# Pacing an interleaved projection stage by a running credit instead of one step per call

## The diff under test

`s1_drive` no longer emits one step per call. Every call adds S1_RATE to a credit (`s1_ctr[0]`), also a call that then returns because of `s1_max`; steps are emitted while their number (`s1_ctr[1]`) is below the credit plus 24. With 8 tiles and 32 chunks, S1_RATE is 1.3 x 744 / 1312 = 0.737. The argument `n` is not used any more, so `s1_drive(12)` counts as one call. The steps themselves, `s1_max` and `s1_finish` stay as they are.

```diff
     s1_q = [(ti, s1_gen(ti)) for ti in range(NT1)]
     s1_max = [1]
+    s1_ctr = [0.0, 0]
+    S1_RATE = 1.3 * (NT1 * 93.0) / max(NCH * 41.0, 1.0)
+
     def s1_drive(n=1):
-        while n > 0 and s1_q:
+        s1_ctr[0] += S1_RATE
+        while s1_ctr[1] < s1_ctr[0] + 24 and s1_q:
             if s1_q[0][0] > s1_max[0]:
                 return
             try:
                 next(s1_q[0][1])
-                n -= 1
+                s1_ctr[1] += 1
             except StopIteration:
                 s1_q.pop(0)
```

## The program it belongs to

```python
qkv = silu(causal_depthwise_conv(x @ W_qkv, conv_w))   # q, k, v: 16 heads of 128
a, bb, gate = split(x @ W_ab, [16, 32])
beta = 2 * sigmoid(bb);  g = -exp(A_log) * softplus(a + dt_bias)
q = l2norm(q) * 128**-0.5;  k = l2norm(k)
def step(S, t):                       # scan over tokens
    S = S * exp(g_t)
    S = S + outer(k_t, (v_t - k_t @ S) * beta_t)
    return S, q_t @ S
o = rmsnorm(o * silu(gate)) * o_norm_w
x = layernorm(x + o @ W_o)
x = layernorm(x + ternary(ffn_w) @ absmax_int8(x) + bias)
```

## Where the time went without the edit

| | us |
|---|---|
| median of 13 runs | 10968.31 (10907.87 to 11077.45) |
| profiled execution, its own time | 10950.57 |
| profiled execution, span of the slowest core (core 4) | 10949.0 |
| PE busy | 6486.4 (59%) |
| DVE busy | 4514.0 (41%) |
| ACT busy | 2635.2 (24%) |
| POOL busy | 1299.5 (12%) |

### One profiled run, no edit

The page is one execution under the profiler, slowest core; times in us unless marked ns, Lnnn a source line. Parts: engine busy times, 40 slices in busy tenths (PEclk is TensorE's granted clock), DMA queues, the critical chain, the costliest instruction groups (busy, mean ns, idle before and its releaser), DMA issues.

```text
span 10949.0 us, 120128 instructions; the slowest of 8 cores (10846.2 to 10949.0 us)
## 1 busy us (share of the span) xinstructions
PE 6486.4 (59%) x36760; PEld 3670.1 (34%) x37123; DVE 4514.0 (41%) x11377; ACT 2635.2 (24%) x4496; POOL 1299.5 (12%) x1708
## 2 busy tenths in 40 slices
PE   6567674466557755685458545754545543277776
PEld 2334433333333433343234323432323321133333
DVE  2023333543343334342544354435454455244454
ACT  1122232223222222222223222322222221111111
POOL 2122120022002200120012001200000001400000
PEclk9777796788667765676679667965565665588888
DMA  8666473066106620472038203720000002411221
GB/s 99 79 81 82 58 92 53 13 79 82 32 11 73 83 35 13 56 87 40 20 49 94 41 19 49 92 40 20 11 18 13 11 15 98 139 58 58 63 63 50
DMA packets 1177121, 593.57 MB, mean 54 GB/s; under 512 B 903328, under 2 KB 1135104, under 8 KB 1163952
## 3 DMA queue, kind: packets, MB, share of 16 engines
q0 software_dynamic: 992448, 372.09, 28.5%
q1 hardware_dynamic: 184048, 213.76, 6.8%
HBM read 751.80 MB, written 126.35 MB: 80 GB/s over the span
## 4 chain that ended last, share of the span: by engine, by line
PE 44%; DMA 15%; DVE 15%; issue 8%; ACT 8%; another core or an unknown queue 5%; DVEq 4%; ACTq 1%; POOL 0%; PEldq 0%; SPq 0%; POOLq 0%; PEld 0%
PE pCH L133 11%; PE ps_q L133 10%; PE ps_s L133 10%; DMA wabb<-w_ab 6%; DMA wqb<-w_qkv 5%; PE psA L133 4%; PE psB L133 4%; PE pSQ L133 3%; DVEq L92 3%; DMA ghb<-gH_d 2%; ACT expd L176 1%; ACT nbar L142 1%; DVEq L106 1%; ACT L176 1%
## 5 line engine op out<-in xcount | busy, mean ns | idle before, releaser
L133 PE MATMUL pCH<-wchn,nbar 128*128 128x256 bf16 x3072 | 697.7, 315 | 578.7 <-DVE nbar L141 322.5
L133 PE MATMUL ps_s<-xf,wqb 128*128 128x512 bf16 x2986 | 801.5, 427 | 124.9 <-DMA wqb<-w_qkv 86.9
L133 PE MATMUL ps_q<-xf,wqb 128*128 128x512 bf16 x2946 | 777.1, 420 | 147.2 <-DMA wqb<-w_qkv 71.4
L141 DVE CAST wchn<-pCH 128x512 bf16<-128x512 f32 x768 | 508.9, 687 | 529.6 <-PE pCH L133 517.3
L133 PE MATMUL pCH<-wchn,ident_b 128*128 128x256 bf16 x3072 | 706.1, 318 | 0.0
L133 PE MATMUL ps_q<-wabb,xf 128*128 128x256 bf16 x2048 | 365.7, 355 | 551.2 <-DMA wabb<-w_ab 549.9
L141 DVE COPY tails<-qpre 128x3 bf16<-128x3 bf16 x384 | 73.4, 191 | 1428.7 <-ACT qpre L176 1426.5
L141 DVE CAST ntok<-pSQ 128x512 bf16<-128x512 f32 x384 | 265.4, 691 | 940.5 <-PE pSQ L133 937.3
L128 POOL DMA_DIRECT2D wqb<-w_qkv x384 | 443.1, 1154 | 1767.1 <-PE ps_s L133 862.3
L133 PEld LDWEIGHTS pCH<-wchn,nbar 128*128 128x128 bf16 x3072 | 296.2, 108 | 770.4 <-issue 699.2
L142 ACT ACTIVATE wchn<-pCH 128x512 bf16<-128x512 f32 x768 | 430.8, 597 | 299.4 <-PE pCH L133 298.2
(11 more groups left out here) (189 smaller groups left out, 12031.2 us busy)
## 6 DMA issues: line engine op xcount, KB each, us to landing
wqb<-w_qkv POOLq DMA_DIRECT2D x384, 512.0 KB, 7.2
wabb<-w_ab POOLq DMA_DIRECT2D x64, 1024.0 KB, 9.5
qkc_s<-sq_out POOLq DMA_DIRECT2D x384, 128.0 KB, 5.9
fw<-ffn_w SPq DMA_DIRECT2D x32, 1024.0 KB, 5.0
xin<-x SPq DMA_DIRECT2D x32, 1024.0 KB, 4.8
y<-outb SPq DMA_DIRECT2D x32, 1024.0 KB, 5.1
xb<-x POOLq DMA_DIRECT2D x128, 128.0 KB, 3.9
sg_s<-sgate SPq DMA_DIRECT2D x256, 64.0 KB, 1.6
```

Source lines behind the costliest of these rows:

```text
L133: t.matmul(d, l, r, start=a, stop=b), deps,
L141: return self._emit(e, (lambda v, d=dst, s=src: v.tensor_copy(d, s)) if e == "dve" else (lambda s_, d=dst, s=src: s_.activation(d, s, AF.C ...
```

## Expected

PE's in-order queue, on the path to the barrier, was taken as the bound. Four whole tiles at 724 us, plus 66 and 25, gave 10968 + 815 = 11783 us; predicted 11780, 8 in 10 between 11590 and 12020.

## Measured

Run time went up by 7.9%.

The changed kernel takes 11798.48 us (median of 11 runs, 11723.43 to 11909.47); the kernel before, run beside it again, takes 10953.49 us (48 runs). The ratio is 1.0787, 95% interval 1.0747 to 1.0826: slower by 845 us. Some executions, whatever the kernel, are slower by some per cent at a lower granted clock of TensorE; the ratios compare the others alone, so they can differ a little from the quotient of two medians, and one of the two runs of the changed kernel without weight loads (11474.77 us) is left out for it.

A forecast was written before the change was run, and what follows sets the result against it.

The forecast's parts named there:

- Credit and bursts: In s1_drive: credit grows while s1_max blocks, so tiles 4 to 7 come whole and lose their overlap, 724 us.
- Price of a whole tile: Projection tile on PE's queue: 502 us whole, from tile 0 without start-up waits, against 321 us interleaved.
- The beginning: Tile 3's 34 steps in one call: 66 us; the first call's 25 steps instead of 12: 25 us.
- The spreading worth nothing: Tiles 1 to 3: 0.74 instead of 1 step per call gains nothing, work added per step being the same.
- The other side: Rival: sparser tiles 1 to 3 hide more, whole tiles cost at most 321 us; near 10900 us, chance of faster 0.03.

## Review

### Why the prediction was right

The prediction said slower, 11780 us in a range of 11590 to 12020; the kernel took 11798.48, ratio 1.0787 (1.0747 to 1.0826). The main cause is that the credit grows while the next tile is held back, so that the program emits tiles 4 to 7 of the projection whole, in one call each, and in-order queues then run them with nothing of the recurrence beside them: 185 us for each of the four tiles, 740 of the 845 us lost.

- *Credit and bursts.* The prediction counted 34 steps of tile 3 in one call and then four tiles of 93. The trace shows the four: chunk 8 took 709 us where a chunk without projection takes 192, and the next three 192 to 201. This is shown to be the cause from both sides. When the credit was stopped while the tile was held back, and the pacing else kept, the kernel took 10931 us, ratio 0.9946 (0.9891 to 1.0001). When the kernel before was given the four whole tiles and nothing else of the change, it took 11790 us, ratio 1.0777 (1.0673 to 1.088). Its traced last chunk comes 762 us later than in the kernel before, against 848 us in the changed kernel; in it the chunks in which the changed kernel has the 34 steps of tile 3 took 86 us less.
- *Price of a whole tile.* It was taken as the time of tile 0, which runs alone in both kernels, without its start-up waits, 502 us, less 321 us for an interleaved tile: 181 us. Measured over eight cores: 1293 - 1108 = 185 us. The difference was better than its terms, which is in part luck. With 191 us for a chunk alone, an interleaved tile adds 1108 - 4 x 191 = 344 us and a whole one 1293 - 4 x 191 = 529; both terms were some 25 us low, and this cancels.
- *The beginning.* 66 us were forecast for the 34 steps of tile 3 in one call and 25 for the larger first call; chunk 7 ended 97 us later. The sum came out, its terms did not. Chunk 3 ended at 2194 us against 2196 before: tiles 1 and 2 are done by then in both kernels, so the 13 steps that the first call brings forward are moved and not added, and no cost of them is seen. The four chunks with the 34 steps took 98 us longer and not 66 (82 in the pair of traces without the weight loads of tiles 4 to 7). The count of 34/93 gave every step the same price, but the first steps of a tile are mostly the column blocks, which cost more; this reason is argued and was not tested alone.
- *The spreading worth nothing.* With 0.74 instead of 1 step per call and no bursts, a stretch of four chunks with a tile took 1103 us against 1108. The cores of one kernel differ by more than that.
- *The other side.* It wanted the whole tiles to cost no more than interleaved ones through a higher clock. In the tile alone the granted clock was indeed 0.83, but the four chunks of the recurrence, now alone, ran at 0.61, and over the stretch it was 0.70 against 0.72 (core 1). PE was busy longer, not less: 32 us over eight cores.

What a whole tile loses was open in the prediction, which said that each job fills the other's gaps. The traces of all eight cores divide the 185 us: 89 are waits of the recurrence's matmuls, nearly all for DVE and ACT (303 to 392 us), 47 are waits for weights (79 to 126), 32 are PE's busy time and 17 the rest. The waits for weights are easy to see and are not the main loss. With the weight loads of tiles 4 to 7 left out of both kernels, whole and interleaved stretches were still 153 us apart (1167 and 1014 us), so the loads carry some 32 of the 185 us; 86 of the 153 were again the recurrence's waits and 29 PE's busy time. The recurrence's waits are short, 1 to 2 us for many of them, and grow by their number: on one core PE waited for one tile of the recurrence, nbar, 60 times in an interleaved stretch of four chunks and 96 times in one with a whole tile. PE's longer busy time, for the same matmuls, goes with a lower granted clock (mean 0.69 against 0.71).

The Trainium skill, in Perfetto Trace Analysis, section Optimization Strategy, says that a kernel with several regimes, whose most-contended engine changes over time, may gain from interleaving them. The traces here agree, with the price of taking it away: 185 us for a tile that takes 518 us by itself (core 1).

### What to carry to other kernels

Where a program interleaves two jobs by emission order, follow a pacing rule call by call against the gates that hold a job back: a credit that grows while the job is blocked turns into a burst at the release, and the burst runs alone in every in-order queue. Price it from a stretch of the trace where one job already runs alone, such as its first tile, less what an interleaved tile adds to the period, and take both from the same cores. Do not price a part of a tile by its share of the steps when the steps differ. Stop the credit while the gate is shut, or spend it in small steps; how evenly the steps then lie mattered little here.

### What the runs showed of the hardware that was not expected

The same work, a whole tile of one program, took 377 us on a core and 434 us on the same core two tiles later, and nearly all of the difference goes with the granted clock. These are windows of the changed kernel without the weight loads, where PE waits for little in a tile: on core 0 its first and third whole tile, and on core 4 the third.

```profile
3439.00:3816.00 377.00, 288.76 (x1612) 149.95 (x1609) 65.75 (x331) 79.07 (x154) 45.49 (x65) 0.92 0.14 29
5712.00:6146.00 434.00, 340.21 (x1628) 165.47 (x1627) 69.84 (x346) 83.42 (x164) 45.57 (x65) 0.78 0.12 26
...
5746.00:6125.00 379.00, 288.38 (x1594) 150.45 (x1611) 66.21 (x332) 79.18 (x154) 45.62 (x65) 0.92 0.14 29
```

PE is busy 51 us longer in the slow tile and idle 6 us longer. In this third tile the four cores 0 to 3 all had a clock of 0.77 or 0.78, cores 4 and 5 had 0.92 and cores 6 and 7 0.84. The kernel with its loads shows the same: in the third tile 0.72 to 0.75 on cores 0 to 3 and 0.83 on cores 4 to 7, in the first one the other way round, 0.82 to 0.84 and 0.75 to 0.77. So the clock of a tile differs between neighbouring groups of cores that do the same work.

How the matmuls look in such a spell, timeline of PE and windows, core 3 of the kernel without loads:

```profile
4705.36 4.36 PE L133 MATMUL ps_q<-xf,wqb 128*128 128x512 bf16 x16 [0.89 <-ACT sq_out L176]
4709.55 1.23 PE L133 MATMUL ps_s<-qpre,diag 128*128 128x512 bf16 x4
...
4747.90 3.61 PE L133 MATMUL ps_s<-xf,wqb 128*128 128x512 bf16 x16 [0.89 <-ACT sq_out L176]
4751.35 1.19 PE L133 MATMUL ps_q<-qpre,diag 128*128 128x512 bf16 x4
...
4705.00:4736.00 31.00, 27.06 (x100) 10.42 (x100) 4.38 (x29) 5.61 (x10) 3.75 (x5) 0.81 0.09 22
4741.00:4753.00 12.00, 9.75 (x43) 3.89 (x41) 2.65 (x17) 3.17 (x6) 1.50 (x2) 0.98 0.09 22
```

From start to start, 16 matmuls take 3.45 us in the second pair (4751.35 - 4747.90, 216 ns each) and 4.19 us in the first (262 ns each), in one tile and with the same short idle time before. The Trainium skill, in TensorE: Matmul & The Clock Gate, section "Wait — 56ns, not 53.3ns?", gives 215.7 ns for a 512-column matmul at 2.4 GHz and 426.7 ns at 1.2 GHz. The 216 ns agree. The 262 ns lie between the two figures and fit the granted clock of their window: 216 / 262 = 0.82, and the rows show 0.81. In windows of half a us from 4705.4 to 4720.4 us the trace has 0.81 in every one, so as far as it resolves the clock this is a steady value of its own and no change between full and half. What sets it no run here isolates; PE's density alone does not, for in the window from 4705 to 4736 us cores 0 and 1, in the same tile, were at 1.00 with PE busy 25.6 and 25.8 us, against 27.1 us on core 3.

Taking the loads away did not make PE's matmuls slower: over eight cores and four tiles a whole tile had PE busy 331 us at a clock of 0.80 with its loads and 310 us at 0.86 without.
